# Graph attention on one core: the list of free nodes from a count over ranks and two running sums

### What is the reference?

```python
q = (h @ Wq).reshape(n, H, DK); k = (h @ Wk).reshape(n, H, DK); v = (h @ Wv).reshape(n, H, DK)
e = jnp.einsum('ehd,ehd->eh', k[src], q[dst]) / np.sqrt(DK)
m = segment_max(e, dst, num_segments=n)
ex = jnp.exp(e - m[dst])
attn = ex / segment_sum(ex, dst, num_segments=n)[dst]
a = segment_sum(attn[:, :, None] * v[src], dst, num_segments=n).reshape(n, DM)
x = layernorm(h + a @ Wo, ln1_g, ln1_b)
f = relu(x @ W1 + b1) @ W2 + b2
out = layernorm_plain(h + layernorm(x + f, ln2_g, ln2_b))   # h: the input rows
```

### Which lines change?

For each destination that is the last edge of its run, its node number less the number of distinct destinations up to it is the number of free nodes below it (its gap). The count is now made over these gaps in place of node numbers (125 rows by 80 columns: two blocks of 125x40 ranks). The free node of rank r is then r plus the number of destinations whose gap is at most r, which is a running sum over the counts (two scans, and offsets for the rows from three small products). The one-hot list steps LS, VAL, LIST and the transpose TURNL are gone. The gaps are computed in FLAG and FILLI, turned in TURNF and cut into digits in DIG, which COUNT now waits for. The small tables move from `rows` and `x_rows` to `att`, so that a node job no longer shares memory with them, and the first V step (`att`) waits for the list to be written. The weight sums are turned by four products with every 16th column of the identity in place of four full transposes. In the last round, the final normalization of N0, E0 and E1 is made on VectorE (`z9`) and no longer on ScalarE (`z`). All keys of PLAN are new: FILLI, COUNT and ROFF now stand before the first TXD on TensorE, and N jobs have a period of their own.

```diff
-PERIOD = 7513
+PERIOD = 7502
+SLOT_PERIOD = {"N0": 7488, "N1": 7498}
 PLAN = {
     "pe": """
-!TURN -101869; !FOLD -79104; !OFFS -63500; !TURNF -51256; !COUNT0 -91653; !COUNT1 -84827; !COUNT2 -84274;
-!COUNT3 -51047; !COUNT4 -47900; !ROFF -29876; !LIST0 -22742; !LIST1 -20998; !LIST2 -20145; !LIST3 -15216;
-!LIST4 -7578; !LIST5 -5366; !LIST6 2718; !LIST7 3165; !LIST8 10867; !LIST9 11877; !TURNL 20377;
+!TURN -226708; !FOLD -36858; !OFFS -226654; !TURNF -217262; !COUNT0 -212469; !COUNT1 -205690; !COUNT2 -202895;
+!COUNT3 -199907; !COUNT4 -192671; !ROFF -147200; TXD0 -73158 -1994 64639 64956 64585;
...
+        position = ex_flat[0:CT, 7 * R:8 * R]
+        behind = zs[0:CT, R:2 * R]
+        gaps = zs[0:CT, 2 * R:3 * R]
...
+        below_f, ones_f = (nT[:, :, :].rearrange("p a b -> p (a b)")[:, P * n:P * n + P] for n in (4, 5))
+        counts, run, place_no, listed = (att[0:R, 1, NL * n:NL * n + NL] for n in range(4))
...
  GN0, GN1 (gathers of node jobs)
                     on.wait_ge("list_done", 1)
-                    on.wait_ge("bias_kept", 16)
...
+            def one_hot_high(dest, parts, digits, name):
+                dve.tensor_tensor(dest[0:parts, :, :], column_b[0:parts, :].rearrange("p (a n) -> p a n", a=1).broadcast_to([parts, T8, NL]),
+                                  digits.rearrange("p (t a) -> p t a", a=1).broadcast_to([parts, T8, NL]), ALU.is_equal)\
+                    .then_inc(s[name], 1)
...
  FLAG
+                    on.wait_ge("position_set", 1)
+                    dve.tensor_tensor(behind, idx_f[0:CT, 1, :], position, ALU.subtract).then_inc(s["behind_set"], 1)
+                    on.wait_ge("behind_set", 1)
+                    dve.scalar_tensor_tensor(behind, repeats, -float(SKIP), behind, ALU.mult, ALU.add).then_inc(s["behind_set"], 1)
...
  FILLI
+                    dve.scalar_tensor_tensor(gaps, repeat_sum, repeat_off, behind, ALU.add, ALU.add).then_inc(s["fill_set"], 1)
...
  CNT
-                    on.wait_ge("digit_done", 2)
+                    on.wait_ge("digits_done", 2)
                     on.wait_ge("counted", c - 1)
-                    one_hot(hot_low[c % 2], R, P, dst_low_b[0:R, T8 * c:T8 * c + T8], "hot")
-                    one_hot(hot_high[c % 2], R, NL, dst_high_b[0:R, T8 * c:T8 * c + T8], "hot")
+                    one_hot(hot_low[c % 2], R, P, row_b[0:R, T8 * c:T8 * c + T8], "hot")
+                    one_hot_high(hot_high[c % 2], R, column_no[0:R, T8 * c:T8 * c + T8], "hot")
...
  DIG: digits of the turned gaps
+                    dve.tensor_scalar(digit_i, turned, 1.0 / CT, 0.25 / CT, ALU.mult, ALU.add).then_inc(s["digit_steps"], 1)
...
  RANK
+                    on.wait_ge("counted", CT // T8)
+                    dve.tensor_copy(counts, pS[0:R, 0:NL]).then_inc(s["counts_kept"], 1)
+                    on.wait_ge("counts_kept", 1)
+                    for b in range(2):
+                        part = counts[:, CT * b:CT * b + CT]
+                        dve.tensor_tensor_scan(run[:, CT * b:CT * b + CT], part, part, 0.0, ALU.add, ALU.max).then_inc(s["row_summed"], 1)
-                elif step[:2] == "LS":
-                    one_hot(hot_low[b], P, P, low_b[:, T8 * c:T8 * c + T8], "hot2")
-                    one_hot(hot_high[b], P, NL, high_b[:, T8 * c:T8 * c + T8], "hot2")
-                    dve.tensor_tensor(values[b][:, 1], hot_high[b], column_b[:, T8 * c:T8 * c + T8]
...
  LIST (DVE)
+                        dve.scalar_tensor_tensor(listed[:, half], run[:, half], offsets[:, b:b + 1], place_no[:, half], ALU.add, ALU.add)\
+                            .then_inc(s["list_set"], 1)
...
+                    dve.tensor_copy(node_idx[0:R, :], listed[:, 0:CT]).then_inc(s["list_done"], 1)
...
  ROFF (PE)
+                    pe.matmul(pF[1][0:R, 300:301], below_f[0:R, 0:R], totals[0], start=True, stop=True)
+                    pe.matmul(pF[1][0:R, 301:302], below_f[0:R, 0:R], totals[1], start=True, stop=False)
+                    pe.matmul(pF[1][0:R, 301:302], ones_f[0:R, 0:R], totals[0], start=False, stop=True).then_inc(s["row_done"], 1)
-                elif step[:4] == "LIST":
-                    for t in range(T8):
-                        ins = pe.matmul(pF[0][:, 0:2 * NL], hot_low[c % 2][:, :, t],
-                                        values[c % 2][:, :, :, t].rearrange("p v n -> p (v n)"),
...
  ZT (PE)
-                        ins = pe.transpose(pS[0:R, P * t:P * t + P], zs[:, 1 + R * t:1 + R * t + R], ident[:, :])
+                        ins = pe.matmul(pS[0:R, HEADS * t:HEADS * t + HEADS], zs[:, 1 + R * t:1 + R * t + R], one_of_head,
+                                        start=True, stop=True)
...
+                    elif what == "z9":
+                        on.wait_ge("shifted", nth("dve.r3", slot, i))
+                        for t in range(2):
+                            ins = dve.tensor_scalar(w[n][:, t, :], w[n][:, t, :], rs[3][n][:, t:t + 1], shift[n][:, t:t + 1],
+                                                    ALU.mult, ALU.add)
```

More of the change, by code:

```diff
@@ L29 @@
[L29 to L38, removed]
@@ new lines @@
+V0 16469 69116 75204 74756 90354; O0 57770 80939 80954 87730 125484; TXD1 -64355 -1491 64799 65334 64774;
+TXS1 -36528 33187 70908 71092 70098; Q1 -30521 35124 70917 71264 71305; K1 -21318 41157 72799 72270 78335;
+V1 20408 71268 76093 76076 101094; O1 61165 81118 81643 90816 125894; TXD2 -44641 15262 68203 70003 65408;
+TXS2 -29273 36375 71961 71716 71852; Q2 -26305 36752 71232 71435 74918; K2 -19590 44710 72968 72372 78687;
+V2 31435 74111 76669 77010 107404; O2 64047 81346 81657 92552 128317; TXD3 -44614 15940 68467 70333 66151;
@@ new lines @@
+TXS3 -27585 37922 71981 71717 72904; Q3 -19586 40356 72121 72061 75563; K3 -17496 49127 73371 73270 78707;
+V3 36388 75210 77881 77789 108312; O3 64111 81914 81703 93528 138781; S 9981 51907 73576 73960 84460;
+ZT 22673 67030 74807 75132 96017; RZ 28327 69379 75661 75977 101487; N0.T 85121 85349 84797 103014 221217;
+N0.F1 86058 86763 86265 113232 224933; N0.F2 86633 87027 87047 113693 238500; N1.T 76017 81012 81768 87587 121647;
+N1.F1 77560 81620 83101 89720 125401; N1.F2 79053 82609 83195 91805 126971; E0.T 82600 83083 83096 93124 141975;
@@ new lines @@
+TXS0 -64860 15149 70086 70066 69889; Q0 -25455 39422 71074 71106 70840; V0 16516 70996 76644 76976 91723;
+TXD1 -74993 -725 64771 66144 65982; TXS1 -62257 26497 70738 70646 69996; Q1 -15568 42384 71428 71160 71242;
+V1 19707 72989 76942 77246 97999; TXD2 -66330 6361 68308 69649 66634; TXS2 -48621 39919 71568 71473 71338;
+Q2 -11380 42453 71839 72060 72019; V2 47499 77189 78750 80660 110634; TXD3 -65492 6371 68314 69935 66759;
+TXS3 -36362 41992 71591 71504 71702; Q3 -8409 42551 72091 72536 73266; V3 52805 78444 79246 81465 113342;
@@ new lines @@
+S 8428 62595 74729 74661 83510; N0.sd 64160 83215 83359 88710 143335; N0.norm 74766 84016 83719 92868 157788;
+N0.T 84908 84913 84429 97268 164558; N0.F1 86090 86255 86140 98282 171775; N0.sq 87150 87335 87241 99010 192918;
+N0.sq3 88225 88783 88837 123035 237616; <N0.z 90058 90779 89766 130410 239793; N1.sd 52011 79895 79838 80853 98736;
+N1.norm 55257 80019 82018 82017 104060; N1.T 70683 81782 82693 82036 110556; N1.F1 75526 82457 83204 83496 114875;
+N1.sq 80450 83670 83541 90009 131760; N1.sq3 84880 85722 86998 94024 158868; N1.z 87071 87448 87191 100209 191259;
@@ new lines @@
+E0.sd 74285 82520 82609 85109 118917; E0.norm 74838 82609 82732 85218 125820; E0.T 82311 82909 83213 89995 133979;
+E0.F1 83225 83541 83408 91637 137576; E0.sq 84129 85055 84481 97800 147436; E0.sq3 87222 86899 86060 103990 173286;
+<E0.z 87465 88277 88217 111259 173813; E1.sd 77188 83462 82922 98003 134005; E1.norm 82400 83564 83358 98572 142424;
+E1.T 83421 83916 83685 101578 147405; E1.F1 84869 84199 84200 110428 157077; E1.sq 86539 85778 85564 114360 170678;
+E1.sq3 87506 87720 88293 124565 209820; <E1.z 88963 89135 89259 125837 173244
@@ new lines @@
+K0 -24437 43013 71943 71792 72722; W0 19953 66607 75875 75648 88840; N0 22427 68278 76313 75830 95451;
+G0 31442 68742 76471 76420 97186; L0 35348 72589 76669 76895 100510; H0 57274 80837 81429 83914 114029;
+TXD1 -79329 -3453 64683 66546 65016; TXS1 -45650 37376 70498 70521 70448; K1 -20303 43339 72242 71841 73151;
+W1 26835 70428 76366 75766 94911; N1 27721 72550 76458 76607 97766; G1 38949 74459 76727 77038 102871;
+L1 45084 75019 76914 77141 102255; H1 58422 81368 81448 84817 115028; TXD2 -63430 6534 67858 69325 65736;
@@ new lines @@
+TXS2 -26631 39877 70972 71066 71124; K2 -17915 45765 72901 72270 73538; W2 36782 75165 77110 77426 100579;
+N2 41811 76172 77985 78565 105640; G2 63321 82881 80176 90521 131484; L2 50907 76995 78628 80271 106066;
+H2 59639 81568 81584 90130 124686; TXD3 -53831 10099 67888 69357 66185; TXS3 -25902 41352 70982 71216 71138;
+K3 -6948 46278 72986 72657 73880; W3 45914 76285 77131 77761 103637; N3 51163 77251 78357 79469 105675;
+G3 64561 83215 81439 91248 132813; L3 52171 77855 79991 80698 106239; H3 65273 81929 81912 91516 124797;
```

(117 more changed lines are left out.)

170 lines of the change are left out of this document (44 added, 126 removed).

### What does the profiler show before the change?

How to read it: one execution, slowest core, us unless ns; L and a number is a source line. 1 busy time by engine, 2 the same in 40 slices (tenths; PEclk the granted TensorE clock), 3 DMA queues, 4 the chain that set the end, 5 groups by cost and what they waited for, 6 DMA issues and landing times. The chain is left out here.

```text
span 737.0 us, 11142 instructions
## 1 busy us (share of the span) xinstructions
PE 677.6 (92%) x3683; PEld 515.8 (70%) x3683; DVE 600.2 (81%) x1442; ACT 486.1 (66%) x1017; POOL 401.2 (54%) x360
## 2 busy tenths in 40 slices
PE   4999999999799989999999999999999999986840
PEld 3776687777577767777787777777778777764620
DVE  6667586799489769998988999889899899799781
ACT  3333133857467766886697677769766778588793
POOL 8220075467465646764854867575547714766413
PEclk9997999999899999999999999999999999999975
DMA  7920033653373447346544735743665352554542
GB/s 230 238 66 15 1 92 92 142 127 108 116 150 92 153 122 154 106 140 123 146 136 132 157 112 167 118 137 128 152 144 153 112 101 86 154 112 129 127 100 83
DMA packets 39695, 91.20 MB, mean 124 GB/s; under 512 B 10419, under 2 KB 11718, under 8 KB 39638
## 3 DMA queue, kind: packets, MB, share of 16 engines
q0 software_dynamic: 31392, 82.48, 43.5%
q1 hardware_dynamic: 8246, 8.02, 3.9%
HBM read 49.97 MB, written 20.99 MB: 96 GB/s over the span
## 5 line engine op out<-in xcount | busy, mean ns | idle before, releaser
L516 ACT ACTIVATE squares<-rows,nmean 125x512 bf16<-125x512 f32 x200 | 142.2, 713 | 30.3 <-DVE nmean L858 11.8
L436 POOL DMA_DIRECT2D x_rows<-be_all x40 | 51.2, 1469 | 70.1 <-ACT rows L534 41.7
L910 PE MATMUL pP<-wo_hi,aT_hi 128*125 128x512 f32 x160 | 68.3, 427 | 3.0 <-DVE aT_lo L816 3.0
L383 POOL DMA_INDIRECT out_dram<-rows,node_idx x40 | 45.8, 1145 | 45.7 <-ACT rows L560 37.3
L379 POOL DMA_INDIRECT xd<-in_x_dram,dst_idx x40 | 51.3, 1282 | 32.9 <-PE pT L970 21.6
L560 ACT ACTIVATE rows<-rows,shift,rs 125x512 f32<-125x512 f32 x80 | 60.4, 806 | 13.0 <-DVE shift L883 10.9
L910 PE MATMUL pP<-xTs_hi,wv_hi 128*128 128x500 f32 x160 | 67.7, 423 | 0.0
L910 PE MATMUL pP<-xTd_hi,wq_hi 128*128 128x500 f32 x160 | 64.9, 406 | 0.0
L910 PE MATMUL pP<-xTs_hi,wk_hi 128*128 128x500 f32 x160 | 64.4, 402 | 0.0
L910 PE MATMUL pP<-wo_lo,aT_hi 128*125 128x512 f32 x160 | 64.1, 401 | 0.3 <-issue 0.3
L910 PE MATMUL pP<-wo_hi,aT_lo 128*125 128x512 f32 x160 | 63.9, 399 | 0.3 <-issue 0.3
(11 more groups left out here) (183 smaller groups left out, 1809.9 us busy)
## 6 DMA issues: line engine op xcount, KB each, us to landing
x_rows<-be_all POOLq DMA_DIRECT2D x40, 512.0 KB
dst_row<-in_dst_dram SPq DMA_DIRECT2D x9, 250.5 KB
q<-in_L_gnn_Wq_dram SPq DMA_DIRECT2D x1, 1024.0 KB, 5.7
rows<-in_L_gnn_Wk_dram SPq DMA_DIRECT2D x1, 1024.0 KB
rows<-in_L_gnn_Wv_dram SPq DMA_DIRECT2D x1, 1024.0 KB, 6.4
x_rows<-in_L_gnn_Wo_dram SPq DMA_DIRECT2D x8, 128.0 KB
xd<-in_x_dram,dst_idx POOLq DMA_INDIRECT x40
xs<-in_x_dram,src_idx POOLq DMA_INDIRECT x40
```

What stands on the lines that cost most here:

```text
L383: pool.indirect_dma_start(out, bass.IndirectOffsetOnAxis(ap=table[:, column:column + 1].bitcast(U32), axis=0), rows, None, bounds_check=N ...
L436: pool.dma_start(xr_wide[n], be2_all[:, :].rearrange("p (a d) -> p a d", a=1).broadcast_to([P, 2, D]), accum_op=ALU.add).then_inc(s[f"be_a ...
L516: ins = act.activation(squares[:, t, :], w[n][:, t, :], ACT.Square, bias=nmean[c][n][:, t:t + 1], accum_out=sq[c][n][:, t:t + 1])
L910: ins = pe.matmul(acc, left(a, k), right(b, k), start=(k == 0 and a == b), stop=(k == KC - 1 and a == 1))
```

### What were the times without the change?

| | |
|---|---|
| Time, median of 3 | 736.78 us (735.37 to 739.01) |
| The profiled execution | 738.67 us, its span 737.0 us, mean granted TensorE clock 0.961 |
| PE busy | 677.6 us (92%), 3683 products |
| DVE busy | 600.2 us (81%) |
| ACT busy | 486.1 us (66%) |
| POOL busy | 401.2 us (54%) |
| LIST products (PE, L957) | first start 47.0 us, last start 89.0 us |
| `node_idx` written (DVE, L713) | at 90.0 us |

### What happened to the run time?

Run time went down by 3.1%.

The changed kernel takes 712.57 us (median of 4, 710.62 to 718.61) beside 736.08 us for the kernel before: a ratio of 0.9689, 95% interval 0.962 to 0.9758. On a second chip it was 712.01 us (median of 6) beside 736.62 us, a ratio of 0.9654 (0.9626 to 0.9683).

The account below looks back on a forecast made before the run. The prediction took TensorE as the bound: 737 us, less 30 (list products 24.1, clock 3, weight sums 3), plus 2 for the start, less 3 for the drain, about 706 us, range 697 to 716 us.

Parts of the forecast that it names:

- TensorE sets the time: After the first transposes, TensorE bounds the kernel, busy 197.4 of the 200 us between 200 and 400 us.
- all of the 24.1 us would be saved: Round 0 on TensorE: the 80 list products at 470 ns, with no idle time before them, go entirely.
- a clock that no longer falls around these products: Around the list products: 3 us back for projections that no longer run at the low clock level.
- the longer start: Counting, running sums and offsets before TensorE's first transpose: mostly hidden under the loads, charged 2 us.
- the narrow products: Weight sums on TensorE: four products of eight columns replacing four 128-column transposes save an estimated 3 us of 6.0 us.
- The feared 50 to 60 us: Slower case at the start: counting holds transposes back until then, adding 35 us, about 741 us; slower given 0.02.
- the drain: The last 22 us, TensorE idle: early node jobs and last normalizations moved to VectorE shorten it by 3 us.

### Why was the prediction right, and where two of its steps missed?

**The main cause.** The kernel is faster since 24.1 us of TensorE work, the 80 one-hot list products of round 0, are out of a queue that is full. With 80 products of the same shape put back, read by nobody and with nothing else of the old list, the kernel took 738.97 us in place of 712.01 us: 27.0 us, which is the whole gain and a little more. The prediction said that TensorE sets the time, that all of the 24.1 us would be saved, and that about 3 us would come on top from a clock that no longer falls around these products: 27.1 us. The mechanism is borne out, but the match to a tenth is luck. In the two profiled executions the copies cost 25.6 us of TensorE's busy time, 24.1 of their own and 1.5 of other work at the low clock, about 3 us of it fell into idle time, and the spans are 21.9 us apart. The granted clock from 29 to 100 us was 0.88 with the products, in the kernel before and with the copies, and 1.00 without them in the second profile of the changed kernel. It isn't 1.00 whenever they are gone: it was 0.95 with the new list and the old order of steps, where TensorE waits 3.0 us for VectorE just before 62 us.

**What else the change does.** With the copies in it the kernel still has the early list, less VectorE and ScalarE work than before, 3 us less of counting products, the longer start, the narrow products and the new order, and it took 2.4 us more than the kernel before. So all of these together gain nothing; which of them gain and which lose was measured for the narrow products, the order and the last normalizations only. The early list and the lighter VectorE and ScalarE were not tried alone.

**The longer start.** Charged with 2 us; the first projection starts at 29.00 us instead of 25.96 us, so 3.0 us. The first transposes start 5.9 us later, so about half of the longer chain in front of them was hidden under the loads. The feared 50 to 60 us did not come.

**The narrow products: the wrong sign.** The prediction took four products of eight columns to be cheaper than four transposes of 128 columns, by 3 us in all. They are dearer, by 4.0 us over the ten rounds: 0.80 us from the first to the next instruction in most of them, beside 0.35 us. The step that failed is that cost goes by the columns that move. A transpose of float32 is one record in the profile, a float32 product is two, each with a weight load of its own of 125 columns. These loads start 0.11 us apart whether 8 or 128 columns move (0.87 us for 8 loads, 0.44 us for 4), so the step costs what its loads cost. In the Trainium skill, TensorE: Matmul & The Clock Gate, LDWEIGHTS, the time of a weight load goes by its own columns, about P/1.2 ns, an estimate of 104 ns for 125 columns. The spacing of 0.11 us is close to that, while the single load is listed with 183 to 189 ns and overlaps the next. The Trainium skill, FP8 and Floating Point Precision, TensorE Precision Notes, says that true float32 makes four passes through the array; the trace bears out that a float32 product is more than one, with 80 records for 40 products, and doesn't show how many passes a record makes.

**What the narrow products cost at the end.** With full transposes the changed kernel took 702.54 us, 9.5 us less; with the old order of steps the same swap moved 723.17 us to 721.14 us only. The direct cost, read step by step, is 4.0 us in the new order and 3.5 us in the old one. In the new order most of the rest is a 4.14 us standstill of ScalarE near 570 us. It is in both profiles of the changed kernel, in that with the copies and in that with the last normalizations on ScalarE, and it is in neither the profile with full transposes nor those in the old order. Over the round that holds it the kernel with narrow products loses 5.2 us, where 0.3 us are direct. What makes it was not found.

**The order of steps: a term that was not in the sum.** The prediction counted nothing for it but the drain (the end, from TensorE's last products on). With the new list and nearly the old order, the last normalizations on ScalarE again, the kernel took 723.17 us: only 13.5 of the 24.6 us were gained. There TensorE's busy time fell by 24.4 us (677.6 to 653.2), but its idle time rose by 9.0 us (59.4 to 68.4): 4.9 us at the start, and 5.4 us between 29 and 100 us, where the list products had stood in time that would otherwise be idle. In the new order the busy time fell by 25.6 us and the idle time rose by 0.9 us only. It has 2.7 us of idle time between 29 and 100 us, and between 100 and 200 us it lacks a 7 us standstill of ScalarE for which TensorE waits 4.8 us in the kernel before and 4.9 us with the old order and the new list; the standstill near 570 us takes 3 us of that back. So part of what the order is worth is which of these unexplained standstills a kernel has. Without the new order the time would have been outside the forecast range of 697 to 716 us, though nothing in the sum stood for it.

**The drain.** 3 us were forecast. From the last feed-forward products to the end it was 26.3 us before and 24.0 us after: 2.3 us, of which 1.6 us are the last normalizations on VectorE (25.6 us with them on ScalarE).

A sum with measured terms: 736.6 - 27.0 (products and their clock) + 3.0 (start) + 4.0 (narrow products, direct) - 2.3 (drain) = 714.3 us. TensorE's idle time between 100 and 600 us is 8.2 us before and 6.7 us after; these 1.5 us make it 712.8 us, and 712.0 was measured. This last term is read from windows and wasn't isolated. Beside the forecast of 706 us, the narrow products missed by 7.0 us, the start by 1.0 and the drain by 0.7, all the same way, and the order that wasn't counted gave a little back. That the time came out only 6 us off and within the range is luck in that part.

### What carries over to other kernels?

Before work is taken out of a full queue, ask what its place would be filled with: in this kernel the removal gave 13.5 us with nearly the old order of steps and 24.6 us with a new one and three normalizations moved to VectorE. A copy of the removed work that nobody waits for is a cheap way to price one engine's share apart from everything else that a change does. And a product with few moving columns isn't cheap when its stationary side is full and float32: count weight loads and records in the profile, not columns.

### What did the runs show of the hardware?

- Narrow float32 products: 40 products of 125 stationary and 8 moving columns are 80 records with 80 weight loads; 40 transposes of 128 moving columns are 40 records with 40 loads. The loads of both start 0.11 us apart at full clock (0.87 us for 8, 0.44 us for 4), though each is listed with 183 to 189 ns.
- Engines stand still at times with nothing to wait for that the profile knows ("remote"). Once this is an accident of one execution: 6.07 us of ScalarE and 4.63 us of VectorE around 62 to 67 us, and not in another execution of the same kernel. More often it comes back at the same step: 4.1 us of ScalarE between 568 and 594 us in all four profiles that have the new order and the narrow products, and 7.2 to 7.3 us of ScalarE between 171 and 189 us in all three profiles with the old order. They explain why one kernel's runs differ by 8 us (710.62 to 718.61) only in part, and their cause is open.
- The granted clock falls around the list products though TensorE has no idle time there (71.00 of 71.00 us busy, mean clock 0.88): projections took 0.62 us behind the first 16 of them and 0.38 us ahead of them, at the two levels of 1.2 and 2.4 GHz.
